# Layer 0's MLP on each token's two chosen experts only, and PSUM banks given out while the order is made

## The diff under test

Layer 0 is cut into two pieces of four batches. When the four batches of a piece have their gate logits, the position of every (token, chosen expert) pair in a list sorted by expert is computed, each expert's part being rounded up to a multiple of 256 rows. GpSimd scatters the split rows (640 float16 each) into a DRAM buffer by indirect DMA; both buffers are first filled with blank rows. A piece always has 2 * 4 + 3 = 11 groups of 256 rows. Each group is read back, turned into columns (`rows_T`, `xg`), and run through `up` and `down` with the weights of its one expert, whose number is read from SBUF by the DMA queue's engine (`w_back`). So layer 0 has 22 groups of 256 rows, where the kernel before has 4 chunks x 4 experts of 512 rows, which are 32 groups of 256. The results go to DRAM (`y_out`), and when all groups of the piece are done, each token's two rows are gathered (`got`), weighted and added (`mixed`). All four experts' weights are split and kept at the start, with GpSimd allowed to take some of the low parts. Layer 1's MLP starts once the last batch of layer 0 is added. The columns buffer is laid out by batch, a third TM buffer is there, the Householder steps start after the second piece's gates, and the scheduler picks the PSUM bank when it places a step.

```diff
+X_AFTER = 0
+PIECES = ((0,1,2,3),(4,5,6,7))
+GROUPS = tuple(2 * len(p) + NE - 1 for p in PIECES)
+ROW = 640
...
+MOST = dict(up_mm=4, down_mm=2)
+LAST = ("qkv_mm", "qk_T", "tqk_T", "xb_T", "rows_T")
...
+
+    def __init__(self, n):
+        self.items, self.free = range(n), Frees([] for _ in range(n))
+
+    def take(self):
+        i, _, last = super().take()
+        h = Hold(i, last)
+        return h, h, h
...
+                    asks = [h for h in qu[0].holds if h.turn != turn]
+                    if len(asks) > len(came) or asks and len(asks) + held.get(qu[0].kind, 0) > MOST.get(qu[0].kind, NBANKS):
+                        continue
+                    if qu[0].kind in LAST and any(x.end is None for h in asks for r in h.after for x in r.over):
+                        continue
+                    if asks:
+                        begin = max(begin, came[len(asks) - 1][0])
                     key = (begin if begin > lane.clock + NEAR else lane.clock, qu[0].index)
...
+            h.turn, h.n, h.before, place[i] = turn, i, banks[i], st.kind
+            banks[i] = h.after
         if st.kind in TABLES and TABLES[st.kind] != table:
             table, begin = TABLES[st.kind], begin + TAB
...
+        def x_start(e):
+            for p in range(len(PIECES)):
+                started.append(do(sp, "x_init", 0.1, raises="x_init", incs=16, p=p, src=[blank, saved[1, e], saved[2, e]]))
+            ones_of[B - 1] = do(dve, "last_ones", 0.5, raises="g_top", incs=2, src=started)
+            yield
 
         x_load(act, 0)
...
-                        y = do(dve, "w_lo", 0.1 + (b - a) * 0.0011, dst=dst, blk=blk, a=a, b=b, scale=s, i=i, src=ld, hi=x, free=before)
+                        lane, cost = sooner([x], (dve, 0.1 + (b - a) * 0.0011), (pool, 0.3 + (b - a) * 0.0042))
+                        y = do(lane, "w_lo", cost, raises=f"w_lo_{lane.name}", incs=2 if lane is pool else 1, dst=dst, blk=blk, a=a, b=b, scale=s, i=i, src=ld, hi=x, free=before)
                         fin += [x, y]
...
-                tok["wp", L] = [do(sp, "wp1_in", 0.1, incs=80, w=I[w], bias=I[b], zero=xt_ones)]
+                while ("wab", len(PIECES) - 1) not in tok:
+                    yield "wait"
+                z = do(pool, "wp1_zero", 1.0, raises="xt_ones", src=tok["routed"])
+                tok["wp", L] = [do(sp, "wp1_in", 0.1, incs=80, w=I[w], bias=I[b], zero=z)]
...
+        def w1_load(L, key):
+            if L:
+                yield from w1_split(L, 0)
+                return
+            while ("route", key[0]) not in tok or len(saved) < 2 * NE:
+                yield "wait"
+            tok["w1"] = [do(sp, "w_back", 0.6, raises="w1_back", incs=16, dst=W1, src=scr_w1, key=key, which=tok["route", key[0]], free=w1_rd[0], saved=[saved[1, e] for e in range(NE)])]
+            w1_rd[0] = []
+            yield
+
+        def w2_load(L, key):
+            if L:
+                yield from w2_split(L, 0)
+                return
+            while ("route", key[0]) not in tok or len(saved) < 2 * NE:
+                yield "wait"
+            tok["w2"] = [do(sp, "w_back", 0.6, raises="w2_back", incs=16, dst=W2, src=scr_w2, key=key, which=tok["route", key[0]], free=w2_rd[0], saved=[saved[2, e] for e in range(NE)])]
+            w2_rd[0] = []
+            yield
+
         turns = dict(now=None, last=None, asks=set())
 
...
+        def layernorm_rows(b):
+            w, before = 1, TR[2 * b] + TR[2 * b + 1]
+            _, _, free = rYL[w].take()
...
+            yield
+            z = do(act, "ln_z", 1.08, w=w, b=b, power=p, x=[XW[2 * b], XW[2 * b + 1]], free=free)
+            for t in (2 * b, 2 * b + 1):
+                XR[t] = XR[t] + [z]
+            tok["mv", w] = [z]
+            while (("ada", 0), 3) not in tok or (("ada", 0), 4) not in tok:
+                yield "wait"
+            rows = do(sp, "rows_in", 0.1, incs=16, b=b, src=[tok[("ada", 0), 3], tok[("ada", 0), 4]], free=mod_rd[0])
+            yield
+            lane, cost = sooner([z, rows], (pool, 3.6), (dve, 1.5))
+            m = do(lane, "rows_mod", cost, raises=f"rows_mod_{lane.name}", incs=2, w=w, src=z, rows=rows)
+            mod_rd[0] = [m]
+            yield [m]
+            hi = copy("rows_hi", 0.75 + BIAS, 0.5, b=b, w=w, src=m, free=before)
+            yield [hi]
+            lane, cost = sooner([hi], (pool, 2.6), (dve, 1.1))
+            lo = do(lane, "rows_lo", cost, raises=f"rows_lo_{lane.name}", incs=4, b=b, w=w, src=hi, free=before)
+            rYL[w].free[0] = [lo]
+            for t in (2 * b, 2 * b + 1):
+                TW[t], TR[t] = [hi, lo], []
+            yield [lo]
+            yield from two(rP)
+            _, j, pf = rP.take()
+            _, j2, pf2 = rP.take()
+            m = do(pe, "rows_T", 0.62, s=b, js=(j, j2), src=[hi, lo], free=[pf, pf2])
+            TR[2 * b], TR[2 * b + 1] = [m], [m]
+            yield [m]
+            yield from slot(rF)
+            i, _, ff = rF.take()
+            g = copy("gx", 1.3 + BIAS, 1.0, i=i, js=(j, j2), src=m, free=ff)
+            rP.free[j], rP.free[j2] = [g], [g]
+            yield [g]
+            mms = []
+            for n in range(2):
+                t = 2 * b + n
+                yield from slot(rP)
+                _, j, pf = rP.take()
+                m = do(pe, "gate_mm", mm_cost(7, NE), n=n, i=i, j=j, x=g, w=tok["wg"], free=pf)
+                mms.append(m)
+                yield [m]
+                v = do(dve, "logits", 0.16, t=t, j=j, src=m)
+                rP.free[j] = [v]
+                tok["lg", t] = v
+            rF.free[i] = mms
+            if b == B - 1:
+                flags.add("rows")
+            yield
+
+        def route(p):
...
+            tiles = [2 * b + n for b in PIECES[p] for n in range(2)]
+            T_ = len(tiles)
+            while any(("lg", t) not in tok for t in tiles):
+                yield "wait"
+            lg = [tok["lg", t] for t in tiles]
+            top = do(dve, "g_top", 0.5, incs=2, p=p, lg=lg, free=tok.get("routed"))
+            x = do(act, "g_exp", 0.25, p=p, src=top)
+            mask = do(dve, "g_mask", 1.5, raises="g_top", incs=6, p=p, lg=lg, top=top, made=[consts, xt_ones])
+            yield from slot(rP)
+            _, j, pf = rP.take()
+            m = do(pe, "g_rank", 0.07 * (T_ + 1), p=p, j=j, src=mask, free=pf)
+            yield [m]
+            s = do(dve, "g_slots", 2.4, raises="g_top", incs=12, p=p, j=j, src=m, mask=mask)
+            rP.free[j] = [s]
+            w = do(dve, "g_mix", 1.6, raises="g_top", incs=9, p=p, src=[x, s], mask=mask)
+            e = do(dve, "g_which", 0.6, raises="g_top", incs=4, p=p, src=s)
+            tok["routed"], tok["wab", p] = [w, e], w
+            tok["route", p] = e
+            yield
+            sent = None
+            for b in PIECES[p]:
+                for n in range(2):
+                    for k in range(2):
+                        sent = do(pool, "sent", 1.3, raises=f"sent{p}", incs=16, p=p, b=b, n=n, k=k, src=s, x=TW[2 * b + n], at=started)
+                    yield
+            for t in tiles:
+                TR[t] = [sent] + TR[t]
+            tok["sent", p] = sent
+            yield
+
+        def feed(p):
+            while ("sent", p) not in tok:
+                yield "wait"
+            n = len(PIECES[p])
+            for g in range(GROUPS[p]):
+                b = PIECES[p][g % n]
...
+                    yield "wait"
+                ld = do(sp, "gi_in", 0.1, raises=f"x_in{b}", incs=16, p=p, g=g, b=b, free=TR[2 * b] + TR[2 * b + 1], src=tok["sent", p])
+                yield
+                yield from two(rP)
+                _, j, pf = rP.take()
+                _, j2, pf2 = rP.take()
+                m = do(pe, "rows_T", 0.62, s=b, js=(j, j2), src=ld, free=[pf, pf2])
+                yield [m]
+                x = copy("xg", 1.3 + BIAS, 1.0, b=b, js=(j, j2), src=m)
+                rP.free[j], rP.free[j2] = [x], [x]
+                for t in (2 * b, 2 * b + 1):
+                    TW[t], TR[t] = [x], []
+                tok["xg", p, g] = x
+                yield
+
+        def gather(p):
+            while ("y", p) not in tok:
+                yield "wait"
+            for b in PIECES[p]:
+                u = b % 2
+                rows = do(sp, "gm_in", 0.1, raises=f"gm_in{u}", incs=16, u=u, b=b, free=g2h[u], src=tok[("ada", 0), 5])
+                yield from slot(rSTG)
+                i, _, free = rSTG.take()
+                got = [do(pool, "got", 2.6, raises=f"got{i}_{n}", incs=32, p=p, i=i, n=n, t=2 * b + n, free=free, src=tok["y", p], w=tok["wab", p]) for n in range(2)]
+                yield got
+                ys, adds = [], []
+                for n in range(2):
+                    t = 2 * b + n
+                    y = do(dve, "mixed", 1.1, incs=3, i=i, n=n, t=t, u=u, src=got[n], rows=rows, w=tok["wab", p])
+                    a = do(pool, "x_add", 0.9, t=t, at=YG[i][:, n, 0, :], src=y, x=XW[t], free=XR[t])
```

(166 more changed lines are left out.)

468 lines of the change are left out of this document (328 added, 140 removed).

## The program it belongs to

```
x = x + g_msa * (attention(modulate(ln(x), sh_msa, sc_msa)) @ w_proj + b_proj)
xf = modulate(ln(x), sh_mlp, sc_mlp).reshape(2048, 288)
topk_logits, topk_idx = top_k(xf @ w_gate, 2)            # 2 of 4 experts
gates = softmax(topk_logits)
cw = sum(one_hot(topk_idx, 4) * gates[..., None], axis=1)
hmid = gelu(einsum('tc,ech->eth', xf, w1) + b1)          # 288 -> 1152, 4 experts
eo = einsum('eth,ehc->etc', hmid, w2) + b2               # 1152 -> 288
x = x + g_mlp * einsum('te,etc->tc', cw, eo)
# layer 1: the same block, 16 heads, one MLP 288 -> 1152 -> 288 (exact gelu)
# layer 2: the same block again (tanh gelu); layer 3: the rotation
```

## The kernel as it stood

| | before |
|---|---|
| median of 3 runs | 1353.9 us (1353.74 to 1354.89) |
| span of the profiled execution | 1349.7 us |
| TensorE busy | 1284.4 us, 95% |
| VectorE busy | 904.9 us, 67% |
| ScalarE busy | 783.0 us, 58% |
| GpSimd busy | 441.1 us, 33% |
| DMA | 96.20 MB, mean 71 GB/s |

### Its profile

How to read it: one execution, slowest core, us unless ns; L and a number is a source line. 1 busy time by engine, 2 the same in 40 slices (tenths; PEclk the granted TensorE clock), 3 DMA queues, 4 the chain that set the end, 5 groups by cost and what they waited for, 6 DMA issues and landing times.

```text
span 1349.7 us, 33186 instructions
## 1 busy us (share of the span) xinstructions
PE 1284.4 (95%) x13225; PEld 943.1 (70%) x13225; DVE 904.9 (67%) x1983; ACT 783.0 (58%) x1565; POOL 441.1 (33%) x817
## 2 busy tenths in 40 slices
PE   6677999999999999999999999999999999999997
PEld 3344867767767688877887778777666767676675
DVE  6688888678686665765457644887676855866354
ACT  3756667777656332635356343766564775766652
POOL 4122425425433332322542333333330323232210
PEclk9788999999999999999999999999999999999999
DMA  8521246544443332332323233441000010000001
GB/s 221 156 72 10 38 96 214 171 119 133 101 97 70 91 98 51 37 84 76 96 58 77 60 96 92 88 98 35 6 15 9 24 42 8 9 6 14 2 30 53
DMA packets 81935, 96.20 MB, mean 71 GB/s; under 512 B 40077, under 2 KB 74998, under 8 KB 78454
## 3 DMA queue, kind: packets, MB, share of 16 engines
q1 hardware_dynamic: 81510, 93.79, 28.2%
q10 hardware_dynamic: 272, 0.29, 0.1%
HBM read 73.22 MB, written 16.38 MB: 66 GB/s over the span
## 4 chain that ended last, share of the span: by engine, by line
PE 80%; DVE 8%; ACT 4%; issue 3%; DMA 2%; POOL 1%; SPq 1%; DVEq 0%; ACTq 0%; POOLq 0%
PE P L1627 21%; PE P L1474 13%; PE P L1637 7%; PE P L1639 7%; PE P L1638 7%; DVE NM L1895 4%; PE P L1603 4%; PE P L1501 2%; PE P L1594 2%; PE P L1570 2%; PE P L1491 2%; PE P L1579 1%; PE P L1648 1%; PE P L1634 1%; PE P L1557 1%
## 5 line engine op out<-in xcount | busy, mean ns | idle before, releaser
L1627 PE MATMUL P<-XT,W 128*128 128x256 f16 x3024 | 352.1, 273 | 0.3 <-DVE NM L1895 0.2
L1627 PEld LDWEIGHTS P<-XT,W 128*128 128x128 f16 x3024 | 289.1, 98 | 48.6 <-issue 10.2
L2335 POOL TENSOR_TENSOR X<-X,TM 128x288 f32<-128x288 f32 x144 | 124.2, 864 | 470.1 <-DVE TM L1970 299.3
L1637 PE MATMUL P<-W,H 128*128 128x288 f16 x864 | 247.5, 286 | 0.4 <-DVE H L1964 0.4
L1639 PE MATMUL P<-W,H 128*128 128x288 f16 x864 | 247.1, 286 | 0.0
L1638 PE MATMUL P<-W,H 128*128 128x288 f16 x864 | 247.1, 286 | 0.0
L2242 ACT ACTIVATE G<-P 128x512 f32<-128x512 f32 (+1 forms) x240 | 132.7, 553 | 184.5 <-PE P L1627 171.1
L2231 ACT ACTIVATE ARENA<-P 128x512 f32<-128x512 f32 x256 | 135.9, 602 | 59.7 <-PE P L1594 59.1
L1895 DVE TENSOR_REDUCE NM<-P 128x2 f16<-128x512 f32 x256 | 159.3, 685 | 14.4 <-PE P L1579 13.9
L1474 PE MATMUL P<-WQ,XT 128*128 128x288 f16 x1008 | 143.2, 293 | 9.3 <-ACT ARENA L2231 3.8
L2340 POOL TENSOR_TENSOR H<-G,H 128x512 f16<-128x512 f32 (+1 forms) x97 | 103.1, 1067 | 145.9 <-ACT H L2243 143.3
(11 more groups left out here) (304 smaller groups left out, 2127.5 us busy)
## 6 DMA issues: line engine op xcount, KB each, us to landing
W<-scr_w SPq DMA_DIRECT2D x9, 1440.0 KB, 6.5
W<-scr_w SPq DMA_DIRECT2D x9, 1368.0 KB, 5.9
scr_w<-W SPq DMA_DIRECT2D x4, 1440.0 KB, 7.2
scr_w<-W SPq DMA_DIRECT2D x4, 1368.0 KB, 7.2
STG<-in_L_w SPq DMA_DIRECT2D x8, 576.0 KB, 4.5
STG<-in_L_w SPq DMA_DIRECT2D x9, 432.0 KB, 3.8
STG<-in_L_WT SPq DMA_DIRECT2D x11, 324.0 KB, 4.5
G<-scr_ada SPq DMA_DIRECT2D x24, 144.0 KB, 3.0
```

What stands on the lines that cost most here:

```text
L1627: ins = e.matmul(bank(st)[:, 256 * k:256 * k + 256], W1[:, w, m * 128:(m + 1) * 128], XT[:, x, at:at + 256], start=i == 0, stop=i == 6)
L1637: e.matmul(o, hi, W2[:, 2 * m, :], start=False, stop=False)
L2335: e.tensor_tensor(X[:, t, :], X[:, t, :], TM[st["k"]][:, :], ALU.add).then_inc(st.sem)
```

## Expected

TensorE was taken to set the time: 1284 us of work falls to about 1165, and idle time goes from 65 to 135 us, less 25 for banks, so 1165 + 110 = 1275 us, 8 times in 10 between 1235 and 1315.

## Timing with the edit

The edit saved 4.0% of the run time.

| | before | after |
|---|---|---|
| median | 1353.8 us (4 runs, 1353.63 to 1354.89) | 1298.3 us (4 runs, 1297.61 to 1302.58) |
| span of the profiled execution | 1349.7 us | 1300.7 us |
| TensorE busy / idle in it | 1284.4 / 65 us | 1179.4 / 121 us |
| mean granted clock | 0.989 | 0.969 |
| DMA | 96.20 MB | 166.73 MB |

The ratio is 0.9595 (95% interval 0.9573 to 0.9618): 55 us faster. TensorE lost 105 us of work and gained 56 us of idle time.

What follows compares the result with a forecast made beforehand.

Steps and rivals of the forecast that it cites:

- TensorE's work was put at 1165 us: TensorE over the whole kernel: 1284 us busy, 134 us less for ten groups, 15 us more for transposes, about 1165 us.
- its idle time was put at 110 us: TensorE's idle time: 65 us before, 40 more at the front, 30 more for loads and piece ends, 25 off for banks.
- Ten groups at 13.4 us, 134 us less, and 15 us of transposes more: Layer 0's MLP: 22 groups in place of 32, each 7.3 us up plus 5.9 us down; float16 transposes replace float32 ones.
- The MLP starts late, and this costs 40 us of idle time at the front: Front of layer 0: first group at about 200 us, after four batches' attention, expert splits, scatter and read-back; 40 us more idle.
- Weight loads hidden only in part, last groups and gathers: 30 us: Layer 0's groups: 12.4 us of loads per 13.4 us group, plus waits for each piece's last group and gather; 30 us idle.
- 25 us off for the banks, a guess: PSUM banks chosen when the scheduler places a step: takes 25 us off TensorE's idle time.
- the 70 us of added idle time: TensorE's idle time before the bank term: 40 us at the front plus 30 us for loads, last groups and gathers; 65 to 135.
- The way to the slow side that the forecast named: Loads sharing DMA take twice as long; TensorE waits 11 us in most groups, some 200 us, about 1380 us; slower overall 0.03.

## Looking back

### Why the prediction held in its sum, and where its steps missed

The forecast was 1275 us (1235 to 1315) and the time is 1298.3: right in its direction and inside the range, 23 us off. TensorE's work was put at 1165 us and is 1179; its idle time was put at 110 us and is 121. Behind these two near sums stand steps that missed, some too high and some too low, and that they nearly cancelled is luck.

The main cause of the outcome: ten groups of 256 rows fewer take 105 us off a TensorE that was idle only 65 us of 1350, and 56 us of this are lost again as idle time. The ends of the two pieces alone add 41 us: there layer 1 waits for its rows, which GpSimd gathers one DMA at a time once the last group's results are out. With the gather, the weighting and the sum left out, and so the wait for them, the kernel took 1258.3 us, 37 us less by the ratios. With 32 groups in the new layout in place of 22 it took 1534.1 us. And this balance is positive only together with the other half of the change: with every PSUM bank fixed when its step is made, in place of when the scheduler places it, the routed kernel took 1406.2 us where the kernel before took 1349.7.

1. *Ten groups at 13.4 us, 134 us less, and 15 us of transposes more, net 119 us of TensorE.* Measured 105.0 us (1284.4 to 1179.4). The up half went from 352.1 to 281.1 us, 7.1 us for each of ten groups, and the 300 row transposes cost 21.6 us in place of some 8 us of float32 ones. Part of what is missing is the clock: its mean fell from 0.989 to 0.969, and the run without the gather did the same 12305 matmuls in 1166.7 us of busy time at 0.981.

2. *The MLP starts late, and this costs 40 us of idle time at the front.* The mechanism was right, the size was not. The first group starts at 247 us, not at 200 (before, the first MLP step is at 137), yet the first 240 us hold only 16 us more of idle time and the next 240 us another 8, 24 in all. Attention went ahead in place of the MLP: 80 of layer 0's 128 attention maxima were through by 170 us, 70 before. And the front isn't where the end is set: with three of the four experts' splits left out, 10 us of idle time went from there, and the kernel took 1302.8 us, no less.

3. *Weight loads hidden only in part, last groups and gathers: 30 us.* The loads cost nearly nothing: TensorE waited 3.2 us for them, and with one block of each weight loaded in place of the whole the kernel took 1291.6 us, 7 us less with overlapping intervals. The ends of the pieces cost more than the whole term, 41 us. The forecast named the gather but gave it no chain: 16 gathers at 1.25 us each in one in-order queue, with each batch's additions and layernorm steps behind them.

4. *25 us off for the banks, a guess.* This is the step that failed most. The late choice of banks alone takes 18 us off the kernel before (1334.1 against 1352.3), but some 109 us off the routed one: 74 us of idle time and 31 us of TensorE's busy time. Without this term the forecast would have been 1300 us, still faster; measured without the late choice, the routed kernel is slower, at 1406.2 us. So the 70 us of added idle time were too few for the kernel that they were worked out for (130 us: 195 against 65), and the 25 us given back too few as well; the difference of the two, 45, came near the measured 56. The 25 us were called a guess and had no row behind them.

The way to the slow side that the forecast named, loads at twice their time, did not occur with 22 groups: the W1 loads land after 7.2 us, 6.5 before. With 32 groups they were waited for 27.9 us.

Why the bank choice is worth so much more in the routed kernel was not taken apart, nor was the choice parted from the scheduler's limits on it. The traces show that the 74 us of idle time are spread over all stages: 15 us ahead of the first routed group, 12 from there to the first piece's end, 24 at the two ends of the pieces, where the wait for layer 1's normalised rows grows from 10.7 to 40.1 us, 2 between the ends and 21 after them. A reading that is not shown is that a bank fixed in the order in which steps are made ties a step to an older reader of that bank, and that the scheduler can't get round this once the order that it finds best is far from the order of making. No run isolates that.

The Trainium skill, "Perfetto Trace Analysis", section "Matmul Optimizations", says: "Ensure all 8 PSUM banks are being leveraged to maximize available instruction-level parallelism." No run here uses fewer than the eight banks. What the runs show beside this is that with all eight in use the moment at which a bank is given out still moved the time, by 109 us here and by 18 us in the kernel before.

### What to carry to other kernels

Work taken off the busiest engine was worth its time here only as long as the rest could be reordered around it: 105 us of TensorE's work were worth 55 us. Before costing a change that removes filler work and adds barriers, ask which engine works alone at each barrier, and write down its queue step by step (here 16 indirect DMAs, additions and layernorm steps in one order). Two changes made together should be priced apart and together: here one alone is 1.5% faster, the other alone 4% slower, and both 4% faster. And time won in a stage ahead of a barrier can be given back at the barrier: with three experts' weight splits left out, 10 us of idle time went from the front and the kernel was no faster.

### What the runs showed of the hardware that was not expected

- An indirect DMA of 128 rows holds GpSimd for 0.96 us, and the next follows 0.30 us later, in both directions (32 scatters of 1280-byte rows, 32 gathers of 1152-byte rows). The data lands after that: of the gathers that VectorE waited for, one ran on GpSimd from 489.2 to 490.6 us and landed at 496.1. The Trainium skill, "Perfetto Trace Analysis", section "DMA Instruction — SWDGE (GPSIMD)", says that the profiler's end of such a step is the end of writing descriptors, not of moving the data. The trace agrees: in this case the data came 5.5 us after the step's end.
- Idle time on TensorE costs a second time through its clock. In this stretch of the changed kernel, behind the last groups of the second piece, 10 us each, the second window has the 1.2 GHz level (0.50) for its whole length:

```profile
750.00:760.00 10.00, 2.90 (x27) 2.35 (x25) 6.18 (x14) 0.00 (x0) 8.10 (x9) 0.76 0.39 106
760.00:770.00 10.00, 2.49 (x11) 1.61 (x12) 6.87 (x17) 1.14 (x2) 8.25 (x13) 0.50 0.55 157
```

  TensorE had run 7.9 us of matmuls up to 752.9 us and then stood for 10.7, to 763.6 us. Over the kernels with the same 12305 matmuls, busy time was 1166.7, 1179.4 and 1210.9 us at mean clocks of 0.981, 0.969 and 0.925.
- Weight loads of 1.4 MB, two for each group, with the DMA engines busy 0.74 of the time in 240 to 480 us at 231 GB/s, were hidden behind matmuls but for 3.2 us of waits.
